# Attention probabilities scaled by the reciprocal of their sum on VectorE ahead of the transposes

**Profile.** One profiled execution on the slowest core, in us unless ns is written; L12 is line 12 of the kernel. 1 busy time (PEld: TensorE's weight loads), 2 busy tenths in 40 slices (PEclk: granted clock), 3 DMA queues, 4 the chain that ended last, 5 costly groups with the idle time before them and its releaser, 6 DMA issues. The chain is left out here.

```text
span 2834.6 us, 33986 instructions
## 1 busy us (share of the span) xinstructions
PE 2422.5 (85%) x7915; PEld 1274.7 (45%) x7916; DVE 1536.7 (54%) x2730; ACT 816.6 (29%) x1966; POOL 1349.2 (48%) x1428
## 2 busy tenths in 40 slices
PE   5668839244999999838999999999999999799999
PEld 3334314113777777523444444444444444344444
DVE  5988999984477777743222222222222222256675
ACT  2323313113755665301222222222222222211110
POOL 3000000000155555567666777667767666376554
PEclk8889969676999999959999999999999999999999
DMA  4044232046455543217875544565456655277665
GB/s 147 19 88 86 50 78 56 0 92 198 138 133 164 156 145 102 66 68 239 288 269 166 166 142 164 186 230 185 142 167 209 204 182 167 81 237 242 206 205 164
DMA packets 189040, 427.04 MB, mean 151 GB/s; under 512 B 38931, under 2 KB 68883, under 8 KB 179220
## 3 DMA queue, kind: packets, MB, share of 16 engines
q1 hardware_dynamic: 108436, 261.65, 30.5%
q0 software_dynamic: 49408, 107.66, 13.0%
q10 hardware_dynamic: 31104, 56.64, 5.3%
HBM read 301.39 MB, written 124.42 MB: 150 GB/s over the span
## 5 line engine op out<-in xcount | busy, mean ns | idle before, releaser
L1018 POOL DMA_INDIRECT xg<-tn_d,quarter x864 | 817.5, 946 | 352.4 <-issue 252.7
L1051 PE MATMUL ps_u<-w,xT 128*128 x1728 | 784.9, 597 | 28.8 <-DVE xT L1157 28.4
L1162 DVE TENSOR_TENSOR h<-sg,ps_u 128x256 f32<-128x256 f32 x216 | 91.0, 421 | 808.3 <-ACT sg L1105 808.3
L1051 PEld LDWEIGHTS ps_u<-w,xT 128*128 128x128 f32 x1728 | 312.9, 191 | 346.8 <-issue 346.2
L343 DVE SCALAR_TENSOR_TENSOR acc<-raw,tp,acc 128x4096 f32<-128x4096 f32 x96 | 430.3, 4485 | 48.9 <-ACT acc L274 45.5
L232 PE MATMUL ps_q<-xn,wt 128*128 128x512 f32 x768 | 351.3, 620 | 118.9 <-DMA wt<-in_w_qkv 112.7
L1069 PE MATMUL ps_y<-w,hT 128*128 x864 | 406.1, 592 | 1.5 <-ACT hT L1100 1.5
L849 POOL TENSOR_TENSOR xt<-xt,bo_all 128x512 f32<-128x512 f32 x32 | 41.3, 1290 | 613.9 <-DMA ids_d<-zeros 613.6
L232 PEld LDWEIGHTS ps_q<-xn,wt 128*128 128x128 f32 x768 | 153.2, 202 | 310.1 <-issue 188.4
L1253 POOL DMA_INDIRECT got<-rows_d,place x192 | 209.9, 1093 | 152.1 <-DVE o L1352 59.7
L1157 DVE STREAM_TRANSPOSE xT<-xg 128x512 f32<-128x512 f32 x216 | 238.9, 1106 | 44.9 <-DMA xg<-tn_d,quarter 27.1
(11 more groups left out here) (182 smaller groups left out, 2672.0 us busy)
## 6 DMA issues: line engine op xcount, KB each, us to landing
w<-in_experts SPq DMA_DIRECT2D x64, 1536.0 KB
rows_d<-y ACTq DMA_DIRECT2D x216, 256.0 KB
v<-v_win SPq DMA_DIRECT2D x64, 392.0 KB
v_win<-tmp SPq DMA_DIRECT2D x256, 56.0 KB
k<-k_d SPq DMA_DIRECT2D x8, 1792.0 KB, 12.3
xg<-tn_d,quarter POOLq DMA_INDIRECT x864
rows_d<-zero SPq DMA_DIRECT2D x10, 1024.0 KB, 12.1
xr<-in_x_tok SPq DMA_DIRECT2D x32, 256.0 KB, 2.8
```

What stands on the lines that cost most here:

```text
L1018: nc.gpsimd.indirect_dma_start(out=xg[s][:, f, :], out_offset=None, in_=tn_d.rearrange("n (q c) -> (n q) c", q=QS), in_offset=bass.Indirec ...
L1051: last = nc.tensor.matmul(ps_u[s % 2][:, :], xT[s % 2][:, c * P:(c + 1) * P], w[:, bass.ds(slot, 1), c * 2 * F:(c + 1) * 2 * F].rearrange( ...
```

**Old kernel.**

- time, median of 3 runs: 2836.19 us (2832.58 to 2836.63)
- profiled execution, its time: 2836.41 us
- profiled execution, its span: 2834.6 us
- attention stage: from about 682 us to about 1240 us of the span
- TensorE, ScalarE, VectorE, GpSimd busy, 850 to 1000 us: 137.65, 91.08, 110.08, 83.43 of 150 us
- TensorE, ScalarE, VectorE, GpSimd busy, 1000 to 1150 us: 137.47, 88.58, 112.38, 84.23 of 150 us
- granted clock, 850 to 1150 us: 1.00

**Task.**

```python
def _na2d(q, k, v, kernel, scale):
    ...
    attn = jnp.einsum('nahwe,nahwkle->nahwkl', q, kg) * scale
    attn = jax.nn.softmax(attn.reshape(n, nh, hh, ww, kernel * kernel), axis=-1)
    vg = vg.reshape(n, nh, hh, ww, kernel * kernel, e)
    return jnp.einsum('nahwp,nahwpe->nahwe', attn, vg)
...
    ...
    # _L0_conv_ref: 8 heads of 64, a 7x7 neighbourhood of a 64x64 image
    qkv = jnp.einsum('nchw,oc->nohw', hidden_states, w_qkv)
    qkv = jax.lax.conv_general_dilated(qkv, w_dw, (1, 1), 'SAME', ...) + b_dw[None, :, None, None]
    ...
    q = _apply_rotary(q, theta)
    k = _apply_rotary(k, theta)
    out = _na2d(q, k, v, KERNEL, scale)
    out = jnp.einsum('nchw,oc->nohw', out, w_out) + b_out[None, :, None, None]
...
    # x is 1 x 512 x 64 x 64
    x = x + _L0_conv_ref(_ln_c(x), ...)
    t = _to_tokens(x)
    t = t + _L0_ffn_ref(_ln_t(t), ...)   # router, top 6 of 64 experts, two shared experts
    x = _from_tokens(t, x)
```

**Patch.** The output is divided by the sum of the exponentials earlier. For each unit VectorE takes the reciprocals of two sums and multiplies the two tiles of exponentials (128 x 196 each) in place, one iteration after the exponentials and ahead of TensorE's transposes. The widening on GpSimd, the spreading product on TensorE and VectorE's product of spread reciprocals and output are gone; ScalarE copies the value product straight to `aoT`. Waits on `ps_x` that the spreading product had are gone with it.

```diff
--- before.py
+++ after.py
@@ -413,9 +413,7 @@
         probT = [sb(f"probT{b}", [P, 2 * K_CHUNKS * P]) for b in range(3)]
         low = sb("low", [P, 8])
         total = [sb(f"total{s}", [P, NH]) for s in range(2)]
-        inv = [sb(f"inv{s}", [P, NH]) for s in range(2)]
-        inv_wide = [sb(f"inv_wide{s}", [P, CC, SIDE, Q_COLS]) for s in range(2)]
-        raw_o = [sb(f"raw_o{s}", [P, C]) for s in range(2)]
+        inv = [sb(f"inv{s}", [P, 2]) for s in range(2)]
         aoT = [sb(f"aoT{s}", [P, CC, Q_ROWS, IMG]) for s in range(2)]
         x1 = [sb(f"x1{s}", [P, C]) for s in range(2)]
         tn = [sb(f"tn{s}", [P, C]) for s in range(2)]
@@ -445,15 +443,15 @@
         ps_x = ps("ps_x")
 
         q_in = [sem(f"q_in{s}") for s in range(2)]
-        q_tiled, widened = sem("q_tiled"), sem("widened")
+        q_tiled = sem("q_tiled")
         strip_in, xt_in, x1_out, tn_out, ids_out = [
             [sem(f"{n}{s}") for s in range(2)] for n in ("strip_in", "xt_in", "x1_out", "tn_out", "ids_out")]
         v_in = [sem(f"v_in{s}") for s in range(4)]
         w_in, setup, zeroed = sem("w_in"), sem("setup"), sem("zeroed")
-        scored, masked, exp_done, turned, turn_copied, value_done, o_copied = [
-            sem(n) for n in ("scored", "masked", "exp_done", "turned", "turn_copied", "value_done", "o_copied")]
-        inv_done, spread, heads_done, projected, x1_done, var_done, rstd_done, tn_done, tnT_done, tnT_copied = [
-            sem(n) for n in ("inv_done", "spread", "heads_done", "projected", "x1_done", "var_done", "rstd_done", "tn_done", "tnT_done", "tnT_copied")]
+        scored, masked, exp_done, turned, turn_copied, value_done = [
+            sem(n) for n in ("scored", "masked", "exp_done", "turned", "turn_copied", "value_done")]
+        shared_out, heads_done, projected, x1_done, var_done, rstd_done, tn_done, tnT_done, tnT_copied = [
+            sem(n) for n in ("shared_out", "heads_done", "projected", "x1_done", "var_done", "rstd_done", "tn_done", "tnT_done", "tnT_copied")]
         logits_done, logits_read, nbig_done, routed_exp, taken_done, ranked, ranks_read, rows_done, steps = [
             sem(n) for n in ("logits_done", "logits_read", "nbig_done", "routed_exp", "taken_done", "ranked", "ranks_read", "rows_done", "dve_steps")]
         bias_spread, bias_copied, bias_added = [sem(n) for n in ("bias_spread", "bias_copied", "bias_added")]
@@ -542,7 +540,7 @@
                                          k[s % 2][:, h, :, FIRST_COL[t]:FIRST_COL[t] + K_COLS], start=True, stop=True).then_inc(scored, 1)
 
                 def turn_heads(u):
-                    pe.wait_ge(exp_done, 2 * u + 2)
+                    pe.wait_ge(shared_out, 2 * u + 2)
                     wait(pe, turn_copied, u - 1)
                     for a in range(2):
                         for c in range(K_CHUNKS):
@@ -555,7 +553,7 @@
                     pe.wait_ge(turn_copied, u + 1)
                     if w == 0:
                         pe.wait_ge(v_in[n % 4], 16 * (n // 4 + 1))
-                        wait(pe, o_copied, 2 * (n - 1))
+                        wait(pe, heads_done, 2 * (n - 1))
                     for a in range(2):
                         h = 2 * w + a
                         for c in range(K_CHUNKS):
@@ -589,21 +587,9 @@
                         wait(pe, ranks_read, r)
                         nc.tensor.matmul(ps_x[:, P:P + E], k_sb[:, K_BEFORE:K_BEFORE + P], taken[:, :], start=True, stop=True)
                         nc.tensor.matmul(ps_x[:, P + E:P + 2 * E], ones[:, :], taken[:, :], start=True, stop=True).then_inc(ranked, 1)
-                    T = tile_at(i, 6)
-                    if T is not None:
-                        pe.wait_ge(widened, 2 * (T + 1))
-                        wait(pe, heads_done, T)
-                        if tokens_at(i, 3) is not None:
-                            pe.wait_ge(x1_done, tokens_at(i, 3) + 1)
-                        if tokens_at(i, 7) is not None:
-                            pe.wait_ge(logits_read, tokens_at(i, 7) + 1)
-                        if tokens_at(i, 11) is not None:
-                            pe.wait_ge(ranks_read, tokens_at(i, 11) + 1)
-                        nc.tensor.matmul(ps_x[:, :], k_sb[:, K_SAME:K_SAME + P], inv_wide[T % 2][:, :, :, :].rearrange("p h r c -> p (h r c)"),
-                                         start=True, stop=True).then_inc(spread, 1)
                     r = tokens_at(i, 0)
                     if r is not None:
-                        pe.wait_ge(heads_done, min(TILES_A_STRIP * (r // 4 + 1) + r % 4, NT))
+                        pe.wait_ge(heads_done, 4 * TILES_A_STRIP * (r // 4 + 1))
                         if tokens_at(i, 8) is not None:
                             pe.wait_ge(logits_read, tokens_at(i, 8) + 1)
                         if tokens_at(i, 12) is not None:
@@ -652,7 +638,7 @@
                 def exp_heads(u):
                     T, h = divmod(u, CC)
                     if h == 0:
-                        wait(act, inv_done, T - 1)
+                        wait(act, shared_out, 2 * CC * (T - 1))
                     wait(act, turned, u - 3)
                     for a in range(2):
                         m = 2 * u + a
@@ -671,11 +657,14 @@
                         if T is not None:
                             n = 2 * T + half
                             act.wait_ge(value_done, 2 * (n + 1))
-                            wait(act, heads_done, T - 1)
+                            s, t = divmod(T, TILES_A_STRIP)
+                            if t == 0:
+                                wait(act, projected, 4 * (s - 1))
                             for a in range(2):
                                 at = slice(a * HD, (a + 1) * HD)
-                                nc.scalar.activation(raw_o[T % 2][at, :].rearrange("p (h r i c) -> p h r i c", h=CC, r=SIDE, c=SIDE)[:, :, :, half, :],
-                                                     ps_o[n % 2][at, :].rearrange("p (h a r c) -> p h a r c", a=2, r=SIDE, c=SIDE)[:, :, a, :, :], ACT.Copy).then_inc(o_copied, 1)
+                                left = t * Q_COLS + half * SIDE
+                                nc.scalar.activation(aoT[s % 2][at, :, :, left:left + SIDE],
+                                                     ps_o[n % 2][at, :].rearrange("p (h a r c) -> p h a r c", a=2, r=SIDE, c=SIDE)[:, :, a, :, :], ACT.Copy).then_inc(heads_done, 1)
                     r = tokens_at(i, 5)
                     if r is not None:
                         act.wait_ge(tnT_done, r + 1)
@@ -716,12 +705,16 @@
                         nc.vector.tensor_tensor_reduce(score[m % 4][:, :], ps_s[m % 3][:, 0:KEYS], mask[:, kind, :], -SCALE, 3e38, ALU.add, ALU.min,
                                                        low[:, m % 8:m % 8 + 1]).then_inc(masked, 1)
 
+                def share_heads(u):
+                    T, h = divmod(u, CC)
+                    dve.wait_ge(exp_done, 2 * u + 2)
+                    wait(dve, shared_out, 2 * (u - 1))
+                    link(nc.vector.reciprocal(inv[u % 2][:, :], total[T % 2][:, 2 * h:2 * h + 2]))
+                    for a in range(2):
+                        m = 2 * u + a
+                        nc.vector.tensor_scalar(prob[m % 8][:, :], prob[m % 8][:, :], inv[u % 2][:, a:a + 1], None, ALU.mult).then_inc(shared_out, 1)
+
                 def tail(i):
-                    T = tile_at(i, 3)
-                    if T is not None:
-                        dve.wait_ge(exp_done, 2 * CC * (T + 1))
-                        wait(dve, widened, 2 * (T - 1))
-                        nc.vector.reciprocal(inv[T % 2][:, :], total[T % 2][:, :]).then_inc(inv_done, 1)
                     r = tokens_at(i, 1)
                     if r is not None:
                         dve.wait_ge(projected, r + 1)
@@ -755,15 +748,6 @@
                     if r is not None:
                         link(nc.vector.tensor_tensor(picked[:, :, :], chosen[:, :, :], rank[:, :].unsqueeze(1).to_broadcast([P, TOPK, E]), ALU.mult))
                         link(nc.vector.tensor_reduce(slots_of[:, r * TOPK:(r + 1) * TOPK], picked[:, :, :], AX.X, ALU.add))
-                    T = tile_at(i, 6)
-                    if T is not None:
-                        s, t = divmod(T, TILES_A_STRIP)
-                        dve.wait_ge(spread, T + 1)
-                        dve.wait_ge(o_copied, 4 * (T + 1))
-                        wait(dve, projected, 4 * (s - 1))
-                        nc.vector.tensor_tensor(aoT[s % 2][:, :, :, t * Q_COLS:(t + 1) * Q_COLS],
-                                                ps_x[:, :].rearrange("p (h r c) -> p h r c", r=Q_ROWS, c=Q_COLS),
-                                                raw_o[T % 2][:, :].rearrange("p (h r c) -> p h r c", r=Q_ROWS, c=Q_COLS), ALU.mult).then_inc(heads_done, 1)
                     r = tokens_at(i, 7)
                     if r is not None:
                         dve.wait_ge(logits_read, r + 1)
@@ -808,6 +792,8 @@
```

(14 more changed lines are left out.)

**Forecast.** VectorE's chain to the add of x1 was taken to bound the attention stage. Some 2.2 us a tile removed paid for 2.2 us added; a new 0.4 us wait over 28 tiles gave 2836 + 11 = 2847; predicted 2846 us, range 2818 to 2868.

**Outcome.** Slower: a run takes 3.2% more time than it did.

The changed kernel takes 2930.11 us (2920.58 to 2938.23), against 2836.41 us for the kernel before: a ratio of 1.0323, with a 95% interval of 1.0300 to 1.0347. It is 94 us slower.

A forecast was written before the change was run, and what follows sets the result against it.

The forecast's parts named there:

- Who closes the loop: Attention stage: VectorE's chain from masking to the add of x1, about 10 us in a 16 us tile, bounds it.
- The removed spreading product: TensorE in attention: product of some 1.05 us a tile removed, at most 0.2 to 0.5 us of it freeing VectorE.
- Price of the scaling: VectorE's reciprocal and two 128x196 products: 0.75 us a unit, three units in the chain, 2.2 us a tile.
- What VectorE gets back: VectorE's chain loses a 0.69 us product, a 0.2 us reciprocal, about 0.9 us of comparison stall; together some 2.2 us.
- The new wait for ScalarE: VectorE reaches the scaling before ScalarE's exponentials end: 0.4 us a tile with GpSimd's bias addition, 11 us over 28 tiles.
- The strongest way to the other side: Shorter products and timely ScalarE shrink VectorE's chain about 0.7 us a tile, to 2816 us; faster by over 0.2%: 0.27.

**Why the prediction was wrong.**

The forecast was 2846 us, range 2818 to 2868; measured were 2930 us. The direction was right, and the size was off by a factor of nine (94 us against 10 us).

**Main cause of the outcome.** TensorE's clock. The change makes TensorE wait longer once a tile, ahead of its transposes of the normed tokens tn: 3.0 us each instead of 1.3 us. Behind such waits its granted clock falls from 2.4 to 1.2 GHz, and for 3 to 13 us every matmul takes nearly twice as long (four score passes 1.51 us instead of 0.83 us). Over 700 to 1150 us the granted clock is 0.87 instead of 1.00, and most tiles take 20 to 23 us instead of 16.2 us. With idle matmuls put into the wait, and all else as in the changed kernel, the clock was 1.00 and the kernel took 2852.9 us. So 77 of the 94 us are the half clock with what it sets off, and 17 us are what the change costs at full clock.

**What the half clock sets off.** The late scores put VectorE behind, and in 13 of the changed kernel's 22 tiles between 781.90 and 1231.20 us its scalings or the product with the chosen experts then meet GpSimd's addition of the bias, which holds them up by about 1.7 us. That is some 22 us of the 77 us, an estimate from these two numbers. The tile ends later, TensorE's next wait is longer, and the clock falls again. That the stall needs the half clock is read from the tiles (while attention lasts, none at full clock in the changed kernel has it) and from the run with the filled wait, in whose attention tiles it is missing too; that it is the bias addition is read from the times alone.

**Who closes the loop: right.** The prediction said that VectorE's chain from one masking to the add of x1 sets the tile, with TensorE waiting beside it. With the wait filled by idle matmuls TensorE had only some 0.5 us of it left in three tiles of four, and the tile still took 16.6 to 16.8 us. Adding only VectorE's new work to the kernel before, with nobody waiting for its results, cost 141 us; moving one scaling in four behind the add won 55 us back. Both of these sizes hold effects of the clock as well.

**The removed spreading product: right that it frees little, wrong that this ends its effect.** The prediction put the product's 1.05 us a tile beside the loop and gave 0.2 to 0.5 us of it to VectorE. But work taken from an engine that waits anyway becomes more waiting: in the changed kernel the waits that ended full-clock tiles were about 2.7 us, and a dummy product of the same size in the old place took the common wait down to 1.85 us and the time to 2902.7 us. This is the step that failed: the sum held TensorE's speed fixed while its wait more than doubled, from 1.3 to 3.0 us, and so put the half clock at nothing where it cost 77 us. The granted clock of 1.00 stood in the profile before, and so did the waits of 1.2 to 1.8 us; what a longer wait would do to the clock was not asked, and no rival carried it. The absence of the product alone is harmless: with the division left out altogether the clock was 0.99 and the kernel took 2788.6 us.

**Price of the scaling: nearly right.** The estimate was 0.75 us a unit; the timeline shows 0.66 us (reciprocal at 963.89 us, next instruction at 964.55 us), three times in the chain. Where GpSimd's bias addition met it, the two products alone took some 2.3 us instead of 0.55 us.

**What VectorE gets back: right in size, wrong in part in its cause.** The prediction put the stall of the small comparison at 0.9 us a tile and laid it to GpSimd's widening; the comparison fell from 1057 to 165 ns. But in the kernel before it began inside GpSimd's bias addition in every tile and ended with it, after 0.84 us, in 15 of 23; only in the other eight did it last through the widening. The bias addition is still there after the change. At full clock it falls into VectorE's masking and costs nothing; in tiles at half clock the stall comes back elsewhere. The product with the chosen experts took 898 ns on average in the changed kernel, 554 ns in the kernel before and 550 ns with the wait filled, and the scalings 390 ns against 329 ns with the wait filled.

**The new wait for ScalarE: right in kind, too small.** The prediction put it, with GpSimd's share, at 0.4 us a tile. It is 0.60 us in a common tile and 1.91 us in one tile of four, where ScalarE copies queries for 1.26 us ahead of the exponentials. With the clock held at 1.00 the tiles of the steady part took 16.64 to 16.80 us, and every fourth 17.93 us, a mean of 17.0 us against 16.2 us before: 0.8 us a tile where 0.4 us was forecast, and 17 us in the whole time where 11 us was.

**The strongest way to the other side**, a chain shorter by 0.7 us a tile and 2816 us, did not happen: even at full clock a common tile grew by 0.4 us, with the 0.60 us wait for ScalarE in its chain.

What stays open is why some waits cost the clock and others of the same length do not. In the changed kernel the waits of 2.73, 3.16 and 2.67 us at 800.21, 1231.20 and 1247.82 us kept it, while one of 2.69 us at 816.84 us lost it; with the dummy product three waits of 1.84 and 1.85 us lost it and others of 1.82 to 1.90 us did not. In the kernel before no wait from 780 to 1150 us, the longest 1.84 us, cost it.

**What to carry to other kernels.**

When work is taken from the engine that looks busiest, find where it will stand idle instead, and add the new work of the other engines to that same gap: here 1.3 us a tile became 3.0 us. On TensorE such a gap has a second price, since the matmuls behind it may run at half clock, and that price, with what it set off on VectorE, was four and a half times the delay itself. New work on a chain engine goes behind the result that the others wait for, where its own users allow it, and the chain is to be checked in every kind of tile, also in the one where another engine has extra work. An engine that runs late can meet another's instructions that it missed before, so a stall that a change removes is to be looked for at other places of the new kernel.

**What the runs showed of the hardware.**

- Matmuls that compute nothing made a kernel faster: ten passes of 128x256 in each tile's wait, 2.32 us at full clock, took it from 2930.1 to 2852.9 us.
- Half clock holds on after the wait: from 816.84 us to about 830 us in one tile, though TensorE worked without a gap in nearly all of it (busy 12.66 of the first 12.66 us).
- GpSimd's addition over 128x512 elements (1.29 us) holds up some of VectorE's instructions: a comparison over only 6 elements a partition took 0.84 us instead of 0.17 us, two scalings of 128x196 took 2.33 us instead of 0.55 us. The masking, which takes its scores from PSUM, took 0.36 us beside it and was not held up.
